# A two-layer decoder: bridges opened two blocks ahead, weights dequantised and the last rounding done within a bridge

### What does this kernel compute?

```python
x = _layernorm(x + _L0_attn_ref(x, ...), axis=-1)
x = _layernorm(x + _L0_xattn_ref(x, ctx_1024, ctx_1024, ...), axis=-1)
x = _layernorm(x + _L0_ffn_ref(x, L0_ffn_w_gate, L0_ffn_w_up, L0_ffn_w_down), axis=-1)
x = _layernorm(x + _L1_attn_ref(x, ...), axis=-1)
x = _layernorm(x + _L1_xattn_ref(x, ctx_1024, ...), axis=-1)
x = _layernorm(x + _L1_ffn_ref(x, L1_ffn_Wg, L1_ffn_W1, L1_ffn_W2), axis=-1)

def lpbq_dequant(w):                      # weights: 4 bits in blocks of 32 inputs
    wb = w.reshape(O, I // BLOCK, BLOCK)
    s = jnp.maximum(jnp.max(jnp.abs(wb), axis=-1, keepdims=True) / qmax, 1e-12)
    return (jnp.clip(jnp.round(wb / s), -qmax - 1.0, qmax) * s).reshape(O, I)

def _L0_ffn_ref(x, w_gate, w_up, w_down): # act_qdq rounds to 16 bits by the largest value of all
    x = act_qdq(x)
    up = act_qdq(x @ lpbq_dequant(w_up).T)
    gate = act_qdq(x @ lpbq_dequant(w_gate).T)
    gate = act_qdq(gate * fixed_qdq_u16(jax.nn.sigmoid(gate)))
    o = act_qdq(gate * up)
    return o @ lpbq_dequant(w_down).T
```

### What does the change do?

In bridges without projections of tokens (f0 and x1), and in the last bridge, closing is cut into "open" (transpose and copy out) and "add" (projection, sum, statistics), and a block is opened two blocks ahead of its addition. The last bridge's choosing is cut into "rate" (logits, best expert) and "place" (rank and row). The weight arithmetic is no longer a block of its own: its operations are pieces that are dealt out over the events of the bridge f0. The last rounding of the hidden values moves from `quantised_ffn` into the bridge a1 and is done by token block instead of by feature row. The bridges a0 and x0 keep their sequence of events. f0 gets four banks for its projections where it had six.

```diff
-    TPB, YB, PR, VB = (2, 2, 2, 2) if jobs else (2, 4, 0, 2) if v_job is not None else (2, 6, 0, 0)
+    TPB, YB, PR, VB = (2, 2, 2, 2) if jobs else (2, 4, 0, 2) if v_job is not None or filler is not None else (2, 6, 0, 0)
...
+        if rounding is not None:
+
+            order = [("round", 0), ("round", 1), ("round", 2), ("close", 0), ("round", 3)] + order[1:]
         for g in range(NB):
             order.append(("turn", g))
             follow(g, 0)
@@ -149,17 +152,26 @@
             if g + 2 < NB:
                 order.append(("close", g + 2))
     else:
-        order.append(("close", 0))
-        for g in range(NB + 1):
-            if g + 1 < NB:
-                order.append(("close", g + 1))
-            if g < NB:
-                order.append(("finish", g))
-                interleave([], quarter_of(free_v, g))
+
+        order += [("open", 0), ("open", 1)]
+        for g in range(NB):
+            order.append(("add", g))
             if g > 0:
                 order.append(("turn", g - 1))
+            order.append(("finish", g))
+            interleave([], quarter_of(free_v, g))
+            if g + 2 < NB:
+                order.append(("open", g + 2))
+        order.append(("turn", NB - 1))
+    order = [part for kind, g in order for part in ([("open", g), ("add", g)] if kind == "close" else [(kind, g)])]
+    if filler is not None:
+
+        spread_over = [[] for _ in order]
+        for n in range(filler["pieces"]):
+            spread_over[1 + n * (len(order) - 1) // filler["pieces"]].append(("fill", n))
+        order = [event for n, e in enumerate(order) for event in [e] + spread_over[n]]
...
+                def add(g):
+                    if rounding is not None:
+                        pe.wait_ge(rounded, g + 1)
...
+                def raise_(g):
+                    tokens = hidden[:, :, g * BANK:(g + 1) * BANK]
+                    act.activation(tokens, tokens, ACT.Identity, bias=rounding[2], scale=rounding[0]).then_inc(raised, 1)
...
+                def lower(g):
+                    tokens = hidden[:, :, g * BANK:(g + 1) * BANK]
+                    dve.wait_ge(raised, g + 1)
+                    dve.tensor_scalar(tokens, tokens, MAGIC, rounding[1], ALU.subtract, ALU.mult).then_inc(rounded, 1)
...
+def dequantiser(m, jobs, ident):
+    STEPS = 7
+    blocks = max(o // P * (i // BLK) for _, _, o, i, _ in jobs)
+    scale, inv = ([m.sb(f"{n}{b}", [P, blocks]) for b in range(2)] for n in ("scale", "inv"))
+    q = [m.sb(f"q{b}", [P, blocks, BLK]) for b in range(2)]
+    ps = [m.ps(f"ps{b}", [P, BANK]) for b in range(2)]
+    step, turned, kept = m.sem("step"), m.sem("turned"), m.sem("kept")
+    groups = [(n, i, lo // P, hi // P) for n, (_, _, outs, ins, _) in enumerate(jobs)
+              for i in range(ins // P) for lo, hi in cols_of(outs)]
+    through = [sum(g[0] <= n for g in groups) for n in range(len(jobs))]
+    pieces = [("op", n, k) for n in range(len(jobs)) for k in range(STEPS)]
+    for n in range(len(jobs) - 1, -1, -1):
+        at = min(pieces.index(("op", n, STEPS - 1)) + 4, len(pieces))
+        pieces[at:at] = [("turn", g, None) for g, group in enumerate(groups) if group[0] == n]
+    def vector(dve, piece):
+        kind, n, k = pieces[piece]
+        if kind != "op":
+            return
+        raw, _, outs, ins, arrived = jobs[n]
+        used = outs // P * (ins // BLK)
+        w = raw.rearrange("p o (b i) -> p (o b) i", i=BLK)
+        s, r, t = scale[n % 2][:, 0:used], inv[n % 2][:, 0:used], q[n % 2][:, 0:used, :]
+        def wide(c):
+            return c.unsqueeze(2).broadcast_to([P, used, BLK])
+        if k == 0:
+            dve.wait_ge(arrived, 16)
+        else:
+            dve.wait_ge(step, STEPS * n + k)
+        if k == 0:
+            dve.tensor_reduce(s, w, op=ALU.max, axis=AX.X, apply_absolute_value=True).then_inc(step, 1)
+        elif k == 1:
+            dve.tensor_scalar(s, s, 1.0 / QW, 1e-12, ALU.mult, ALU.max).then_inc(step, 1)
+        elif k == 2:
+            dve.reciprocal(r, s).then_inc(step, 1)
+        elif k == 3:
+            if n >= 2:
+                dve.wait_ge(turned, through[n - 2])
+            dve.tensor_tensor(t, w, wide(r), ALU.mult).then_inc(step, 1)
+        elif k == 4:
+            dve.tensor_scalar(t, t, MAGIC, MAGIC, ALU.add, ALU.subtract).then_inc(step, 1)
+        elif k == 5:
+            dve.tensor_scalar(t, t, -QW - 1.0, QW, ALU.max, ALU.min).then_inc(step, 1)
+        else:
+            dve.tensor_tensor(t, t, wide(s), ALU.mult).then_inc(step, 1)
+    def tensor(pe, piece):
+        kind, g, _ = pieces[piece]
+        if kind != "turn":
+            return
+        n, i, o0, o1 = groups[g]
+        pe.wait_ge(step, STEPS * (n + 1))
+        if g >= 2:
+            pe.wait_ge(kept, g - 1)
+        outs, ins = jobs[n][2:4]
+        flat = q[n % 2][:, 0:outs // P * (ins // BLK), :].rearrange("p (o b) i -> p o (b i)", o=outs // P)
+        for o in range(o0, o1):
+            last = pe.transpose(ps[g % 2][:, (o - o0) * P:(o - o0 + 1) * P], flat[:, o, i * P:(i + 1) * P], ident[:, :])
+        last.then_inc(turned, 1)
+    def scalar(act, piece):
+        kind, g, _ = pieces[piece]
+        if kind != "turn":
+            return
+        n, i, o0, o1 = groups[g]
+        act.wait_ge(turned, g + 1)
+        act.activation(jobs[n][1][:, i, o0 * P:o1 * P], ps[g % 2][:, 0:(o1 - o0) * P], ACT.Copy).then_inc(kept, 1)
+    return {"pieces": len(pieces), "vector": vector, "tensor": tensor, "scalar": scalar}
...
-                act.wait_ge(cells, 3 * (O + 1))
-                for f in range(F0T):
-                    add_magic(O, f, gate[:, f, :], gate[:, f, :])
...
-                for f in range(F0T):
-                    take_magic(O, f, gate[:, f, :])
...
-    order = [("close", 0), ("close", 1), ("finish", 0), ("close", 2), ("finish", 1), ("turn", 0), ("close", 3),
-             ("finish", 2), ("turn", 1), ("choose", 0), ("finish", 3), ("turn", 2), ("choose", 1), ("turn", 3),
-             ("choose", 2), ("choose", 3)]
+    order = [("open", 0), ("open", 1), ("add", 0), ("finish", 0), ("open", 2), ("add", 1), ("turn", 0), ("finish", 1),
+             ("open", 3), ("add", 2), ("rate", 0), ("turn", 1), ("finish", 2), ("add", 3), ("turn", 2), ("finish", 3),
+             ("place", 0), ("rate", 1), ("place", 1), ("rate", 2), ("turn", 3), ("place", 2), ("rate", 3), ("place", 3)]
...
                         then(dve.tensor_copy(count_bf[:, g + 1, :], count[:, :]))
 
+                def settle(g):
+                    at = slice(TB * g, TB * (g + 1))
+
                     then(dve.tensor_scalar(away[:, at], pick[:, at], -float(CAP), float(E * CAP), ALU.mult, ALU.add))
...
+            q_scale, q_inv = m.sb("q_scale", [P, 5]), m.sb("q_inv", [P, 5])
...
+                           filler=dequantiser(Mem(nc, raws, "f0d"), [(raw[0], wg, F0, D, raw_in[0]),
+                                                                     (raw[1], wu, F0, D, raw_in[1]),
+                                                                     (raw[2], wd, D, F0, raw_in[2])], eye))
                     if done(1):
                         return
-                    finish_load(nc, raw_in, 3)
-                    dequantise(nc, "f0d", [(raw[0], wg, F0, D), (raw[1], wu, F0, D), (raw[2], wd, D, F0)], eye)
-                quantised_ffn(nc, "f0q", x_tok, fm_spare, wg, wu, gate, magic_cell)
+                quantised_ffn(nc, "f0q", x_tok, fm_spare, wg, wu, gate, q_scale, q_inv, magic_cell)
             bridge(nc, "a1", x_tok, eye, fm_spare, hidden=gate, w=wd,
                    jobs=[(w[0], None, T, 0.25, bqk[:, 0, :], q_dram, False),
                          (w[1], None, T, 1.0, bqk[:, 1, :], k_dram, True)],
                    v_job=(w[2], None, T, vb, v_sb), quarter=bqk[:, 0, :],
-                   ready=[(a1_in, 16 * len(a1_loads))])
+                   ready=[(a1_in, 16 * len(a1_loads))],
...
+                   ready=[(a1_in, 16 * len(a1_loads))],
+                   rounding=(q_inv[:, 4:5], q_scale[:, 4:5], magic_cell[:, 0:1]))
```

More of the change, by code:

```diff
@@ L83, in bridge @@
            affine=None, jobs=(), v_job=None, scan=None, looks=(), flag=None, arrive=None, ready=(), free_ready=(),
-           quarter=None, aside=None, early=(), beside=(), ring=4, eps=LN_EPS):
+           quarter=None, aside=None, early=(), beside=(), ring=4, eps=LN_EPS, filler=None, rounding=None):
     NB = T // BANK
@@ L151, in bridge @@
     else:
-        order.append(("close", 0))
-        for g in range(NB + 1):
-            if g + 1 < NB:
-                order.append(("close", g + 1))
-            if g < NB:
-                order.append(("finish", g))
-                interleave([], quarter_of(free_v, g))
+        order += [("open", 0), ("open", 1)]
+        for g in range(NB):
+            order.append(("add", g))
             if g > 0:
                 order.append(("turn", g - 1))
+            order.append(("finish", g))
[9 more added lines that the diff above has]
```

(67 more changed lines are left out.)

3 lines of the change are left out of this document (removed).

### What does the profiler show before the change?

How to read it: one execution, slowest core, us unless ns; L and a number is a source line. 1 busy time by engine, 2 the same in 40 slices (tenths; PEclk the granted TensorE clock), 3 DMA queues, 4 the chain that set the end, 5 groups by cost and what they waited for, 6 DMA issues and landing times. The chain is left out here.

```text
span 3075.6 us, 97025 instructions
## 1 busy us (share of the span) xinstructions
PE 2683.8 (87%) x39216; PEld 1523.0 (50%) x39216; DVE 2205.4 (72%) x4475; ACT 1920.2 (62%) x3633; POOL 236.8 (8%) x499
## 2 busy tenths in 40 slices
PE   6799999968999999848267999998679999999595
PEld 3377787642444444333154566665314444443584
DVE  3787878648999999353945888883679999994413
ACT  5266666652788887734743577776517888788222
POOL 2000000021000000000002100000130000000202
PEclk9699999986999999969678899999859999999698
DMA  3333333221111111100003322220131112110244
GB/s 110 99 98 84 99 94 90 79 74 47 39 50 47 39 39 39 30 27 0 0 16 98 103 65 63 62 53 6 48 97 48 39 42 53 39 39 11 89 141 126
DMA packets 120843, 186.60 MB, mean 61 GB/s; under 512 B 32613, under 2 KB 89990, under 8 KB 120474
## 3 DMA queue, kind: packets, MB, share of 16 engines
q1 hardware_dynamic: 114506, 161.63, 18.8%
q10 hardware_dynamic: 4432, 15.21, 1.5%
q0 software_dynamic: 1536, 4.20, 0.5%
HBM read 147.90 MB, written 32.24 MB: 59 GB/s over the span
## 5 line engine op out<-in xcount | busy, mean ns | idle before, releaser
L875 ACT ACTIVATE x1a_probs<-x1a_scores 128x512 f32<-128x512 f32 (+1 forms) x832 | 438.6, 599 | 155.9 <-PE x1a_scores L748 152.9
L875 ACT ACTIVATE x0a_probs<-x0a_scores 128x512 f32<-128x512 f32 (+1 forms) x832 | 438.4, 599 | 154.2 <-PE x0a_scores L748 151.3
L927 DVE TENSOR_REDUCE x1a_max_part<-x1a_ring 128x1 f32<-128x512 f32 x768 | 481.9, 684 | 40.3 <-PE x1a_ring L732 23.5
L927 DVE TENSOR_REDUCE x0a_max_part<-x0a_ring 128x1 f32<-128x512 f32 x768 | 481.6, 684 | 38.8 <-PE x0a_ring L732 21.8
L875 ACT ACTIVATE c_mask<-a0a_scores 128x512 f32<-128x512 f32 (+3 forms) x640 | 319.9, 534 | 186.1 <-PE a0a_scores L756 119.9
L875 ACT ACTIVATE a1a_probs<-a1a_scores 128x512 f32<-128x512 f32 (+3 forms) x640 | 308.5, 534 | 137.1 <-PE a1a_scores L761 81.0
L732 PE MATMUL x1a_ring<-x1a_k_max,x1a_q_max 97*32 97x512 bf16 (+1 forms) x4096 | 343.9, 351 | 28.4 <-DMA x1a_k_max<-x_key_row 27.8
L732 PE MATMUL x0a_ring<-x0a_k_max,x0a_q_max 96*32 96x512 bf16 (+1 forms) x4096 | 342.9, 350 | 17.9 <-DMA x0a_k_max<-kx_parts 17.3
L748 PE MATMUL a0a_scores<-a0a_q_exp,a0a_k_exp 99*32 99x512 bf16 (+3 forms) x2560 | 341.5, 351 | 5.7 <-DMA a0a_q_exp<-a0a_max_row 4.3
L732 PE MATMUL a0a_ring<-a0a_k_max,a0a_q_max 96*32 96x512 bf16 (+3 forms) x2560 | 325.2, 368 | 16.9 <-DMA a0a_band_m<-band_lines 14.4
L748 PE MATMUL x1a_scores<-x1a_q_exp,x1a_k_exp 100*32 100x512 bf16 (+1 forms) x3264 | 323.3, 383 | 9.1 <-DMA x1a_q_exp<-x1a_max_row 4.6
(11 more groups left out here) (363 smaller groups left out, 4054.4 us busy)
## 6 DMA issues: line engine op xcount, KB each, us to landing
e1w_w<-in_L_ffn_W_dram SPq DMA_DIRECT2D x16, 1024.0 KB, 7.9
c_mask<-in_mask_1x1xSxS_ff_dram ACTq DMA_DIRECT2D x12, 800.5 KB, 8.1
q_parts<-a_parts SPq DMA_DIRECT2D x48, 128.0 KB, 1.8
k_parts<-a_parts SPq DMA_DIRECT2D x48, 128.0 KB, 1.8
c_mask<-in_mask_1x1xSxS_ff_dram ACTq DMA_DIRECT2D x1, 3202.0 KB, 15.4
a0a_q_max<-q_parts SPq DMA_DIRECT2D x16, 192.0 KB, 2.9
a0a_q_max<-q_parts SPq DMA_DIRECT2D x48, 64.0 KB, 2.7
a0a_k_max<-k_parts SPq DMA_DIRECT2D x16, 192.0 KB, 3.1
```

Source lines behind the costliest of these rows:

```text
L875: act.activation(probs[(b * NG + g) % 2][kt - kts[0]][0:rows, lo:hi], scores[score_bank(n, b)][0:rows, lo - base:hi - base], ACT.Exp).then ...
L927: dve.tensor_reduce(max_part[:, at, c:c + 1], bank[:, 0:w], op=ALU.max, axis=AX.X).then_inc(emptied, 1)
```

### How fast was the old version?

| what | value |
|---|---|
| time, median of three | 3077.82 us (3074.09 to 3077.89) |
| the profiled execution: time, span of its trace | 3077.43 us, 3075.6 us |
| busy over the span: TensorE, VectorE, ScalarE, GpSimd | 87%, 72%, 62%, 8% |
| granted TensorE clock, mean of the span | 0.915 |
| granted clock in the slices of 76.9 us that hold the bridge f0 and the weights, and the end of the quantised layer and a1 | 0.6 and 0.7 |
| VectorE busy in f0: sums (line 353), statistics (361, 363), root and shift | 5.4, 9.5, 2.0 us |
| VectorE busy in the weights, 21 operations (lines 1310 to 1324) | 23.6 us |
| TensorE busy in f0: output projection, transposes | 20.1, 11.7 us |
| ScalarE: one addition over 2048 elements (line 1404); VectorE: its counterpart (line 1467) | 2087 ns, 1282 ns |

### What was predicted before the run?

Bridges where no engine is full were to lose idle time, VectorE then limiting the bridge ahead of the quantised layer; 21 + 7 + 13 + 9 = 50 us off 3077.8 gave 3028, predicted as 3029 us, between 3014 and 3047.

### Did it help?

Change in run time: -1.6%.

The changed kernel takes 3025.36 us (median of four, 3024.19 to 3032.20), against 3075.95 us before (median of four, 3069.83 to 3077.89): 50.6 us less. The ratio of the means is 0.9844, 95% interval 0.9832 to 0.9856, which is about 48 us. The profiled execution is the longest of its four, 3032.20 us with a span of 3030.4 us.

What follows compares the result with a forecast made beforehand.

Steps and rivals of the forecast that it cites:

- Weights in the bridge: Bridge ahead of the quantised layer: 23.6 us of weight arithmetic runs inside it, 71.1 us becomes 50 us, saving 21 us.
- 41 us of work: VectorE in the bridge ahead of the quantised layer: some 17 us for the bridge plus 23.6 us for the weights.
- 2 us of stalls: Bridge ahead of the quantised layer: 2 us of stalls added to VectorE's work, as an estimate.
- 7 us of tail: Bridge ahead of the quantised layer: the 7 us after the last shift, up to the next VectorE work, stays.
- Last bridge: Bridge with choosing: opening ahead removes about 6 us in each of two blocks, the split some later waits; 13 us saved.
- The waits named: Last bridge: third block's sum waits 6.46 us, second block's choosing starts only at 2892.35; about 6 us saved per block.
- small allowance for GpSimd: Last bridge: the scatter of rows on GpSimd keeps back a little of the 13 us saving.
- Last rounding by token blocks: End of the quantised layer: TensorE starts after a quarter of the additions, 12.4 + 0.3 us becomes 5 us, 7 us saved.
- Bridge with the context's values: Bridge with the value projection: same order as the first, projections fill part of the stalls; 9 us saved, an estimate.
- The way to a slower kernel that was named: Changed bridges: queued weight pieces hold up sums and transposes, idle time stays, new waits come; 3085 us, slower given 0.03.

### Why was the prediction right, and where its terms were off?

The prediction was 3029 us between 3014 and 3047, and 3025.4 us was measured, against 3076 before. The main cause is the one it named: in the short bridges between the stages VectorE, ScalarE and TensorE waited for each other in turn, and opening blocks two ahead, with the weight arithmetic inside the first of these bridges, takes most of this idle time away. The stretch from the last attention output before the quantised layer to the first work in that layer fell from 83.9 to 58.5 us, and VectorE's idle time in it from 44.6 to 20.2 us; the stretch from the last attention to the experts fell from 71.1 to 54.4 us. These two make 42.1 of the 45.2 us between the two profiled spans.

That the sum came so near is in part luck. The forecast took 50 us off, and the medians differ by 50.6; but the two large terms were too small by 4.4 and 3.7 us and the last one too large by 6, so the errors offset each other.

- **Weights in the bridge, forecast 21 us, came 25.4 us.** The forecast gave VectorE, from the bridge's first sum to the first look at the layer's input, 41 us of work, 2 us of stalls and 7 us of tail, 50 us; it took 45.8 us. VectorE is the limit as forecast: from its first operation on the weights to its last shift it is busy for 37.8 of 41.7 us. Behind the first sum these are 35.5 us of work, 3.8 us idle and a tail of 6.5 us. So the stalls came, and the term that was off is the work: 2.4 us of it (the first three operations on the weights) run before the first sum, and the 41 us added up durations of operations that overlap in the trace. What the prediction did not see is whose gain it is. With the weights put back behind the bridge and the blocks still opened two ahead, the stretch takes 67.0 us; with the weights inside and the blocks opened one ahead, 65.8 us. So either part alone brings 16.9 or 18.1 us, and the other then only 8.5 or 7.3 us. VectorE's idle time in the stretch shows why: 44.6 us before, 27.5 and 27.0 us with either part alone, 20.2 us with both. Both remove the same idle time, and their gains do not add up. Nor is all of it waiting: with blocks opened two ahead the bridge's four projections take 14.5 instead of 20.1 us, at the higher clock. I had expected 70 to 74 us and 58 to 61 us for these two, and was wrong on both; one-ahead order leaves stalls that queued work does not fill, because the waiting sum stands ahead of it in the same queue (4.09 us idle, with weight work behind it).
- **Last bridge, forecast 13 us, came 16.7 us.** The waits named (about 6 us for each of two blocks) did go: the third block's sum waits 1.98 us instead of 6.46 and the fourth's nothing instead of 7.33. Opening ahead with the order that goes with it brings about 13.7 us (71.1 to 57.4 us with rating and placing put back together), splitting them about 3 us, by one trace. What ends the stage now is GpSimd: its first scatter starts 12.0 us sooner behind the attention, and its 16 scatters, 1.27 us apart, take 20.4 us from the first to the end of the last, where they took 25.1 with waits between blocks. The forecast's small allowance for GpSimd was not needed: against before it gained. An order that placed the first block 4.9 us sooner did not help, as later blocks came late.
- **Last rounding by token blocks, forecast 7 us, came 8.5 us** up to the first projection (14.9 to 6.4 us behind the layer's last maximum). To the start of the next attention it was 5.2 us in the profiled execution and 7.5 to 8.2 us in three others (118.2 against 110.7, 110.6 and 110.0); with the rounding put back the stretch was 119.6 us. The missing 3 us are projections near the end at half the clock (3.78 instead of 1.98 us for the first four), in one execution more and in another less, with the rounding in either place; the execution in which they took 1.98 us is the one with 110.0.
- **Bridge with the context's values, forecast 9 us, came 3 us or less.** This is the one term that failed. I took the stalls of the first bridge and allowed for the value projections by a guess. The third and fourth block's sums there waited only 2.69 and 4.04 us before the change, where they waited 6.46 and 7.28 in the bridge without the value products; after it they wait 2.18 and 1.30 us. Two things make the difference. VectorE adds value tiles in that time, and TensorE, which has value products to do between the blocks, ran the third block's projection in 3.72 us at a granted clock of 1.00, where the first bridge's took 6.14 us at 0.60. The bridge fell from 44.9 to 41.9 us. With its old order back it took 47.6 us, but there the first block ran at about half the clock; from the first sum on it is 40.8 and 41.3 us in the old order and 36.9 in the new one, less 0.9 us that the new order costs ahead of the first sum. The head split behind it took 79.4 us against 75.5, so nothing reached the next attention in the profiled execution (121.3 us for bridge and head split, 120.4 before); in three others it was 118.5 to 121.8 us, and 123.7 with the old order back.
- The way to a slower kernel that was named (pieces queued in order hold up sums and transposes) is real in part, but small: with the old sequence in the bridge the stretch is 7.3 us longer than in the changed kernel, and still 18.1 us shorter than before.

What stays open: stages that the change does not touch differ by up to some microseconds between executions (the kernel's part up to the end of the first attention took 596.6 to 605.0 us in six traces), so terms of 1 us, such as 1.6 us less in the experts' stage, are not put down to anything; the changed kernel's profiled execution was 4.7 us behind the one before when it reached the first changed bridge. The changed kernel was not run again beside the four runs with one part undone, so the whole times of those (7 to 10 us above its median) say less than the stretches. The number of banks for the projections of the first bridge changed together with the place of the weights and was not tested alone. Whether the last bridge would gain from opening ahead in its old order of finishing and turning was not tried.

### What carries over to other kernels?

Where engines work through one list in order, put the step that feeds a wait (here transpose and copy out) two rounds ahead of the step that uses it, and only then look for other work to put in: the same idle time can be removed only once, so cost each of two such parts with the other already in. Before lending stalls from one stage to another, read that stage's own idle brackets: a like stage with filler work of its own had 2.69 us where its model had 6.46, and before comparing two runs of a stage, look at the granted clock of its first products. And when a chain of waits is gone, ask which queue runs dry last, as the scatters on GpSimd do here.

### What did the runs show of the hardware?

Shorter pauses paid twice. Over the first bridge and the weights, the same 164 matrix instructions were busy for 40.2 us before and for 32.8 us after. A projection of 16 products took 6.14 us at a granted clock of 0.60 after TensorE had stood for 4.45 us, 6.52 us at 0.56 after it had stood for 7.62 and 1.77 us, and 3.62 us at 1.00 where it followed other work directly. A value between 0.50 and 1.00 mixes the clock's two levels, 1.2 and 2.4 GHz. The Trainium skill, page "TensorE: Matmul & The Clock Gate", section "What's actually happening", says that the throttled clock is the default and activity releases it, and that how many products are slow at a kernel's start varies between runs. The traces agree, and show the same in the middle of a kernel: after the same pause of 3.2 us, four products took 1.98, 2.40 or 3.78 us in different executions (granted clock 1.00, 0.80 and 0.50).

A scatter issued from GpSimd is busy for 0.97 us and the next starts 1.27 to 1.28 us after it did (2867.91 to 2869.19), in every trace. By that, 16 of them take some 20 us (an estimate, 16 x 1.27), whatever the order of the other engines; the shortest seen is 20.4 us.
